# First node pass of a graph network kernel: deeper steps, ScalarE's root a step later, loads further ahead, edge fields in two parts

## The edit

The first pass runs with more steps of distance between its stages. TensorE's node projection moves from one step behind to two; ScalarE squares two steps behind and takes the root three behind, before the square; VectorE adds the bias two steps behind and normalizes three behind, ahead of the leaky ReLU, and sums the squares last. The queue that stores the slot copy does so two steps behind instead of one, which lets the next load be issued earlier, and stores the normalized rows five behind instead of three. The payload gathers signal one semaphore for the first 73 groups and another for the last 25. VectorE's stretch on the edge fields is done once for each part, with operations over 292 and over 100 columns; the attributes are now taken before the signal that the fields are ready. GpSimd starts its source gathers after the first part's source numbers, and waits for the second part at group 73.

```diff
+        SPLIT = Q * 3 // 4
...
                 if kind == "N1":      # SP, transfers
-                        now, copy, old = behind(g, 0), behind(g, 1), behind(g, 3)
+                        now, copy, old = behind(g, 0), behind(g, 2), behind(g, 5)
...
-                    steps(sp, 3, do)
+                    steps(sp, 5, do)
...
-                    in_offset=bass.IndirectOffsetOnAxis(ap=hI[:, t:t + 1], axis=0)).then_inc(pay_in, 16)
+                    in_offset=bass.IndirectOffsetOnAxis(ap=hI[:, t:t + 1], axis=0)
+                ).then_inc(pay_in if t < SPLIT * G else rest_in, 16)
...
+                        if n == SPLIT:
+                            pool.wait_ge(src_ready, 2)
                         gather("z_in", lambda k, n=n: XR[n % 4][:, k, :], XC[:, :], srcI, n)
...
-                        now, old = behind(g, 0), behind(g, 1)      # VectorE, N1
-                        if old:
-                            after("d_made", old.n + 1)
-                            after("normed", old.n - 1)
-                            sig(vec.tensor_tensor(sR[old.r % 2][:, :, :], tmp8(bank[2]), bc_k(b2c[:, :], 8), ALU.add),
-                                "d_biased")
-                            sq_sum(old, tmp8(ST[old.r % 2]))
+                        now, d_at, old = behind(g, 0), behind(g, 2), behind(g, 3)
                         if now:
                             free("xc_out", now)
                             sig(vec.tensor_copy(XCt[now.r % 2][:, :, D], slotN[:, bass.ds(now.n * 8, 8)]), "slots_put")
-                            lift(now, bank[1], ht[now.r % 2], b1, lambda: after("d_made", now.n - 1))
+                        if d_at:
+                            after("d_made", d_at.n + 1)
+                            after("normed", d_at.n - 1)
+                            sig(vec.tensor_tensor(sR[d_at.r % 2][:, :, :], tmp8(bank[2]), bc_k(b2c[:, :], 8), ALU.add),
+                                "d_biased")
                         if old:
                             invert(old, 8, ["normed"])
                             row_norm(old, tmp8(hout[old.r]), lambda: free("kept", old))
-
-                    steps(dve, 1, do)
+                        if now:
+                            lift(now, bank[1], ht[now.r % 2], b1, lambda: after("d_made", now.n - 1))
+                        if d_at:
+                            sq_sum(d_at, tmp8(ST[d_at.r % 2]))
+
+                    steps(dve, 3, do)
...
+                    for a_, b_, landed, n_cols in ((0, SPLIT * G, pay_in, SPLIT * G), (SPLIT * G, T, rest_in, T - SPLIT * G)):
+                        dve.wait_ge(landed, 16 * n_cols)
...
+                        own(srcF[:, a_:b_].unsqueeze(2), 0, 1, a_, b_)
+                        link(vec.tensor_copy(srcI[:, a_:b_], srcF[:, a_:b_]))
+                        dve.sem_inc(src_ready, 1)
+                        own(part[5][:, a_:b_].unsqueeze(2), 1, 1, a_, b_)
+                        for r in range(R):
+                            link(vec.tensor_scalar(onehot[:, a_:b_, r], part[5][:, a_:b_], float(r), None, ALU.is_equal))
+                        mix(coef1, cf1, a_, b_)
+                        own(wgt[:, a_:b_].unsqueeze(2), 2, 1, a_, b_)
+                        own(attr[:, a_:b_, :], 3, R, a_, b_)
                     dve.sem_inc(fields_ready, 1)
-                    own(attr[:, :, :], 3, R)
...
-                        now, old = behind(g, 0), behind(g, 1)      # ScalarE, N1
+                        now, old, rooted_at = (behind(g, lag) for lag in (0, 2, 3))
                         if now:
                             after("turned", now.n + 1)
                             after("d_made", now.n - 3)
                             sig(sc.copy(cin[now.r], bank[0]), "moved")
+                        if rooted_at:
+                            root(rooted_at, 8)
                         if old:
                             square(old, ST[old.r % 2], flat(sR[old.r % 2]), "d_biased")
...
-                        if old:
-                            root(old, 8)
-
-                    steps(act, 1, do)
+                    steps(act, 3, do)
...
-                        now, old = behind(g, 0), behind(g, 1)      # TensorE, N1
+                        now, old = behind(g, 0), behind(g, 2)
...
-                    steps(pe, 1, do)
+                    steps(pe, 2, do)
```

More of the change, by code:

```diff
@@ L426, in build @@
         pay_in = sem("pay_in")
+        rest_in = sem("rest_in")
         fields_ready = sem("fields_ready")
@@ L1162, in do, with own, mix @@
                             row_norm(old, tmp8(hout[old.r]), lambda: free("kept", old))
-                    steps(dve, 1, do)
-                elif kind == "R1":
[L1167 to L1187, removed]
+                        if now:
[3 more added lines that the diff above has]
+                    steps(dve, 3, do)
+                elif kind == "R1":
+                    def own(t, f, m, a_, b_):
+                        two, n_ = pg[:, a_:b_, :, f:f + m], b_ - a_
+                        link(vec.tensor_tensor(two[:, :, 1, :], two[:, :, 1, :],
+                                               dup[:, a_:b_].unsqueeze(2).to_broadcast([P, n_, m]), ALU.mult),
+                             vec.tensor_tensor(two[:, :, 0, :], two[:, :, 0, :],
+                                               part[4][:, a_:b_].unsqueeze(2).to_broadcast([P, n_, m]), ALU.mult))
+                        link(vec.tensor_tensor(t, two[:, :, 0, :], two[:, :, 1, :], ALU.add))
+                    def mix(coef, cf, a_, b_):
                         for r in range(R):
@@ L1190, in mix @@
                                 if r == 0:
-                                    ins = vec.tensor_scalar(coef[:, :, b], onehot[:, :, 0], cf[:, 0, b:b + 1], None, ALU.mult)
-                                else:
-                                    ins = vec.scalar_tensor_tensor(out=coef[:, :, b], in0=onehot[:, :, r],
-                                                                   scalar=cf[:, r, b:b + 1], in1=coef[:, :, b],
+                                    ins = vec.tensor_scalar(coef[:, a_:b_, b], onehot[:, a_:b_, 0], cf[:, 0, b:b + 1], None,
+                                                            ALU.mult)
+                                else:
+                                    ins = vec.scalar_tensor_tensor(out=coef[:, a_:b_, b], in0=onehot[:, a_:b_, r],
+                                                                   scalar=cf[:, r, b:b + 1], in1=coef[:, a_:b_, b],
                                                                    op0=ALU.mult, op1=ALU.add)
@@ L1198, in mix @@
                             dve.wait_ge(step, done[0])
-                    mix(coef1, cf1)
-                    own(wgt.unsqueeze(2), 2, 1)
+                    for a_, b_, landed, n_cols in ((0, SPLIT * G, pay_in, SPLIT * G), (SPLIT * G, T, rest_in, T - SPLIT * G)):
+                        dve.wait_ge(landed, 16 * n_cols)
+                        link(vec.tensor_tensor(part[4][:, a_:b_], pg[:, a_:b_, 0, F - 1], dstB[:, a_:b_], ALU.not_equal))
+                        link(vec.tensor_tensor(dup[:, a_:b_], part[4][:, a_:b_], dup[:, a_:b_], ALU.max))
+                        link(vec.tensor_scalar(part[4][:, a_:b_], dup[:, a_:b_], -1.0, 1.0, ALU.mult, ALU.add))
+                        own(srcF[:, a_:b_].unsqueeze(2), 0, 1, a_, b_)
[7 more added lines that the diff above has]
+                        own(attr[:, a_:b_, :], 3, R, a_, b_)
                     dve.sem_inc(fields_ready, 1)
-                    own(attr[:, :, :], 3, R)
                     def do(g, after=after, sig=sig, arrived=arrived, weigh=weigh, tree=tree, pick=pick):
@@ L1234, in _ @@
                     dve.wait_ge(zeroed, 16 * (2 + len(A)))
-                    mix(coef2, cf2)
+                    mix(coef2, cf2, 0, T)
                     link(vec.tensor_tensor(coef3[:, :, :], coef3[:, :, :], wgt.unsqueeze(2).to_broadcast([P, T, R]),
```

## The program it belongs to

```python
# x: 100000 x 64 nodes; 50000 edges (src, dst sorted, type of 8, 8 attributes, weight)
def _rel_graph_conv(h, src, dst, etype, basis, coeff, loop_w, bias):
    W = jnp.einsum('rb,bio->rio', coeff, basis)
    XW = jnp.einsum('ni,rio->rno', h, W)
    agg = segment_sum(XW[etype, src], dst, num_segments=h.shape[0])
    return agg + h @ loop_w + bias
...
h = leaky_relu(_rel_graph_conv(x, ..., basis1, coeff1, loop_w1, bias1))
x = layernorm(x + _rel_graph_conv(h, ..., basis2, coeff2, loop_w2, bias2))
# then three more graph layers of other kinds, each with a residual and a layernorm
```

## The kernel as it stood

| What | Value |
|---|---|
| time, median of 3 runs | 7695.99 us (7690.0 to 7701.59) |
| the profiled execution | 7688.06 us, span 7686.3 us |
| first pass: first payload gather | starts at 274.1 us |
| last payload gather | starts at 793.4 us |
| VectorE's last product of the first pass | starts at 884.88 us, 0.69 us |
| VectorE's stretch on the edge fields | from 888.21 us to 943.12 us |
| GpSimd's first gather of source nodes | starts at 894.44 us |
| busy in the whole span | TensorE 75%, VectorE 66%, GpSimd 65%, ScalarE 31% |

### One profiled run, no edit

How to read it: one execution, slowest core, us unless ns; L and a number is a source line. 1 busy time by engine, 2 the same in 40 slices (tenths; PEclk the granted TensorE clock), 3 DMA queues, 4 the chain that set the end, 5 groups by cost and what they waited for, 6 DMA issues and landing times. The chain is left out here.

```text
span 7686.3 us, 130211 instructions
## 1 busy us (share of the span) xinstructions
PE 5778.2 (75%) x31932; PEld 3877.3 (50%) x31932; DVE 5067.3 (66%) x10628; ACT 2398.1 (31%) x5146; POOL 5031.2 (65%) x4778
## 2 busy tenths in 40 slices
PE   5676588677777788888868888778878887888544
PEld 1244355555555443443445555566657664555433
DVE  9855766666665576666669999645535456999444
ACT  0044311011111355555546666412212221222232
POOL 0477277677777588888877777465646555554577
PEclk8799866688888899999989999889979998999555
DMA  4055333355555465565556666489969986555343
GB/s 168 12 159 166 108 76 76 66 113 116 115 115 111 91 112 105 105 108 108 106 129 188 190 190 188 134 166 181 186 131 190 177 174 118 146 144 130 110 126 102
DMA packets 779445, 1006.46 MB, mean 131 GB/s; under 512 B 197714, under 2 KB 409026, under 8 KB 779038
## 3 DMA queue, kind: packets, MB, share of 16 engines
q1 hardware_dynamic: 576042, 828.70, 33.9%
q0 software_dynamic: 195936, 147.78, 22.2%
q10 hardware_dynamic: 7316, 28.33, 0.9%
HBM read 639.76 MB, written 364.49 MB: 131 GB/s over the span
## 5 line engine op out<-in xcount | busy, mean ns | idle before, releaser
L729 POOL DMA_INDIRECT Z<-A,csrcI x1960 | 1993.0, 1017 | 1009.0 <-issue 530.3
L763 POOL DMA_INDIRECT A<-sums,tgtI x392 | 641.9, 1638 | 146.3 <-issue 117.6
L713 POOL DMA_INDIRECT big<-pay,hI x392 | 390.5, 996 | 398.0 <-DVEq L940 268.2
L1975 PEld LDWEIGHTS bank<-ident,Z 128*128 128x128 f32 x3136 | 492.3, 224 | 241.2 <-issue 241.2
L1973 PE MATMUL bank<-cin,wna 128*128 128x512 f32 x588 | 359.4, 696 | 288.2 <-DMA cin<-x2Ts 108.0
L729 POOL DMA_INDIRECT aux<-XC,srcI x392 | 390.5, 996 | 244.2 <-issue 108.2
L1610 ACT COPY sums<-bank 128x256 f32<-128x256 f32 x686 | 252.7, 368 | 791.5 <-DMA out_x<-sums,dstI 294.5
L1975 PE MATMUL bank<-ident,Z 128*128 128x128 f32 x3136 | 485.1, 306 | 0.0
L1099 DVE TENSOR_TENSOR aux<-wide,coef 128x512 f32<-128x512 f32 x392 | 252.2, 685 | 347.9 <-PE wide L1953 347.0
L729 POOL DMA_INDIRECT Z<-A,UI x392 | 398.8, 1017 | 119.5 <-issue 119.5
L782 POOL DMA_INDIRECT out_x<-sums,dstI x391 | 390.3, 998 | 132.3 <-issue 118.9
(11 more groups left out here) (410 smaller groups left out, 14433.8 us busy)
## 6 DMA issues: line engine op xcount, KB each, us to landing
rows<-lrow SPq DMA_DIRECT2D x392, 256.0 KB
A<-sums SPq DMA_DIRECT2D x588, 128.0 KB
Z<-A SPq DMA_DIRECT2D x588, 128.0 KB
Z<-A,csrcI POOLq DMA_INDIRECT x1960
XC<-big SPq DMA_DIRECT2D x97, 260.0 KB, 2.0
A<-coef ACTq DMA_DIRECT2D x1, 25088.0 KB
X1s<-hout SPq DMA_DIRECT2D x98, 256.0 KB
rows<-srow SPq DMA_DIRECT2D x98, 256.0 KB
```

What stands on the lines that cost most here:

```text
L713: pool.indirect_dma_start(out=pg[:, t, :, :].rearrange("p e f -> p (e f)"), out_offset=None, in_=pay[:, :], in_offset=bass.IndirectOffsetO ...
L729: pool.indirect_dma_start(out=dst(k), out_offset=None, in_=table, in_offset=bass.IndirectOffsetOnAxis(ap=index[:, n * G + k:n * G + k + 1] ...
L763: pool.indirect_dma_start(out=A3[:, :], out_offset=bass.IndirectOffsetOnAxis(ap=tgtI[:, m * G + k:m * G + k + 1], axis=0), in_=sums[m % 4] ...
L1975: ins = te.matmul(col(ps, k), col(Z[g.r].rearrange("p h k d -> p (h k d)"), k), ident[:, :], start=False, stop=k == G - 1)
```

## Timing with the edit

Change in run time: -1.4%.

The changed kernel takes 7583.03 us (median of 4, 7576.22 to 7600.76) against 7692.99 us before (median of 4): 110 us less, ratio 0.9855 with a 95% interval of 0.9843 to 0.9867. The profiled execution has a span of 7574.3 us against 7686.3 us, at nearly the same mean granted clock (0.855 and 0.860).

The account below looks back on a forecast made before the run. The prediction took a ring of waits, with no engine full, to bound the first pass, which the edge fields wait for. Sum: 98 - 4 (drain) - 4 (split) = 90 us off, 7606 us; 8 chances in 10 for 7580 to 7655.

Parts of the forecast that it names:

- 98 us off the first pass: First pass: its 98 steps fall from 5.0 to 4.0 us each, 98 us less, all of it on the path.
- 4 for the drain: End of the first pass: the deeper drain costs about one step, 4 us taken off the gain.
- 4 for the split: VectorE's 55 us stretch on the edge fields: two parts add some fifty short operations, about 4 us.
- A step of 4.0 us: First pass: the longest ring with hand-overs was estimated at 3.9 us and taken as 4.0, against 5.0 before.
- the right ring: First pass: VectorE's bias, maximum and sum, ScalarE's square and scaled copy, slot copy, some 0.3 us of hand-overs: 3.9 us.
- The payload gathers: Beside the first pass: they stay where they are, the last starting at 793.4 us, the pass ending near 790.
- The forecast's remark: Edge fields: the split keeps the last payload gather from holding up the first part; no gain in the sum.
- A lowered clock: First pass: fuller TensorE gets half the clock, step at least 5.1 us, edge pass slowed, near 7715 us; slower: 0.03.

## Looking back

### Why the prediction held, and where its terms were off

The forecast was 7606 us, from 98 us off the first pass less 4 for the drain and 4 for the split. Measured were 7583 us; direction and range held, the gain was 110 us instead of 90, and three of its terms were off by more than the total shows. That the total came so near is in part luck: the first pass gave 64 us more than its term, and a wait that the sum did not have took 46 us back.

**The main cause of the gain.** The first pass runs at 3.31 us a step instead of 5.03, because two rings of waits that closed at nearly the same time were both opened. One went through the engines: the projection of a group was made in the same step as the bias, square, sum and maximum it waits on. The other went through the load, issued only after the previous group's copy. With only the loads moved ahead a step took 5.00 us and the kernel did not move (ratio 1.0005); with only the engines' loops deeper it took 5.38 us and the kernel lost 40 us (ratio 1.0052), with TensorE's granted clock at 0.81 as well, a part that no run took away from the load's; with both the pass ends 162 us sooner. Of these 162 us 104 reach GpSimd's source gathers behind VectorE's stretch on the edge fields. The other 58 are given back: 45.8 us as a wait for the payload gathers, 9.2 us as longer work on the edge fields, and 3 us because TensorE and GpSimd start their part of the edge pass later behind it.

**A step of 4.0 us.** I named the right ring (bias, square, scaled copy, maximum, sum, slot copy) but added full durations and 0.3 us of hand-overs: 3.9. The trace has 3.29 from start to start, since an operation starts 0.08 to 0.10 us before the one ahead of it on the same engine has ended, and a hand-over to the other engine costs only 0.04. This term was 98 us, less 4 for the drain, and measured 162 with the drain in it. When three small copies were put into that ring the step grew from 3.31 to 3.51 us, and when TensorE had one product less the step stayed at 3.29 us, so the ring holds it at that by itself. TensorE, busy 50.00 of 50 us, was at its own limit at the same time.

**The payload gathers.** The forecast left them out of the sum, with the pass ending near 790 us and the last gather at 793.4. With the faster step the pass ended near 723 us, and the gathers became the path. They also ended 18.4 us later: their durations sum to 412.9 us instead of 390.5, 14 us of this beside the faster first pass and 9 us beside VectorE's work on the edge fields, and the pauses between them were 4 us shorter. With the field stretch taken whole behind them the kernel was 31 us slower than as changed; with the pass made 16 us longer it was no slower and VectorE's wait for them shrank from 45.8 to 21.9 us. Both say that the gathers, not the pass, now set the start of the edge pass.

**The split costs 4 us.** Doing the edge fields in two parts stood in the sum as 4 us of cost and nothing else: too low as a cost, and without the gain. Put alone into the kernel before, it cost 13 us (4 to 22): the field stretch grew by 9 us, and the attributes, moved ahead of the signal to TensorE, added a wait of 6.6 us for its first product. In the changed kernel it is worth about 30 us all the same, since 43 us of work on the first part run under the gathers. The forecast's remark that it keeps the last gather from holding up the first part was right in kind, and mattered far more than its place in the sum said.

**A lowered clock.** The feared case, TensorE at half clock because it is fuller, did not come: busy 50.00 of 50 us, its granted clock was 1.00. It came in the opposite place, with the engines deeper and the loads as before, where TensorE stood up to 3.2 us for a load and the granted clock was 0.81 at 500 to 550 us. The forecast also priced its case too low: it took at least 5.1 us for a step at half the clock, and twice TensorE's 3.46 us is 6.9.

### What to carry to other kernels

A wait that fills a profile may be one of two rings that close together; removing it alone may gain nothing, so write down each ring from start to start, over as many steps as it spans, and open all that are near the longest. Then look at what else must be done by the end of the shortened stage: here a stream of gathers that was 90 us early turned into the limit, and the work moved under it kept about 30 us of the gain. Sum rings by start-to-start distances, not durations.

### What the runs showed of the hardware

GpSimd's gathers slow down beside some of VectorE's work, with hardly a transfer under way. Behind the changed kernel's first pass the transfers' share is 0.05 and TensorE is idle, yet from 727 to 770 us, beside the field stretch, 28 gathers were recorded against 33 in the same 43 us when VectorE was idle (the stretch taken whole). Beside the longest operations, with two large operands in SBUF, a gather takes 2.2 to 2.3 us instead of 0.94 (timeline of the changed kernel):

```profile
761.75 2.59 DVE L1178 TENSOR_TENSOR big<-big,dup 128x2336 f32<-128x2336 f32 x1
762.84 2.31 POOL L716 DMA_INDIRECT big<-pay,hI  x1 [0.30 <-issue]
764.25 2.58 DVE L1180 TENSOR_TENSOR big<-big,aux 128x2336 f32<-128x2336 f32 x1
765.45 2.20 POOL L716 DMA_INDIRECT big<-pay,hI  x1 [0.30 <-issue]
766.87 2.59 DVE L1182 TENSOR_TENSOR attr<-big 128x2336 f32<-128x2336 f32 x1
767.96 2.33 POOL L716 DMA_INDIRECT big<-pay,hI  x1 [0.30 <-issue]
770.59 0.94 POOL L716 DMA_INDIRECT big<-pay,hI  x1 [0.30 <-issue]
```

Each of the three long gathers ends 0.81 to 0.83 us after one of VectorE's operations has ended, and the first one behind them is back at 0.94 us. The Trainium skill, SBUF — State Buffer, section "Who interferes with whom", states this as a rule: a VectorE instruction with two SBUF inputs contends with a GpSimd instruction that reads SBUF, since its second input comes through a shared read interface. The durations above agree with it.

The first pass shows the same on a smaller scale. Its layernorm product (`hout<-sR,rs`, 0.69 us) is the operation with both inputs in SBUF (timeline of the changed kernel):

```profile
601.38 0.69 DVE L1129 TENSOR_TENSOR hout<-sR,rs 128x512 f32<-128x512 f32 x1
...
601.51 1.37 POOL L716 DMA_INDIRECT big<-pay,hI  x1 [0.30 <-issue]
...
604.44 0.94 POOL L716 DMA_INDIRECT big<-pay,hI  x1 [0.30 <-issue]
...
604.68 0.69 DVE L1129 TENSOR_TENSOR hout<-sR,rs 128x512 f32<-128x512 f32 x1
```

Of the 223 gathers that start between 400 and 700 us of the changed kernel, 41 take 1.0 us or more, 1.30 on average; in the kernel before it is 12 of 233, 1.07 on average. Each of the 41 starts 0.05 to 0.39 us after such a product has started and ends 0.8 us after the product has ended; a gather that starts ahead of the product, like the second one shown, takes 0.94 or 0.95. So in these traces a gather is late by where it falls in VectorE's step, and not by the transfers: with only the engines deeper the transfers' share from 400 to 700 us is lower than before, 0.49 against 0.53, and still 22 of 228 gathers are that long, 1.28 us on average.
